# A two-layer decoder on one core: the context keys of the last cross attention computed inside the self attention before it

**Profile.** How to read it: one execution, slowest core, us unless ns; L and a number is a source line. 1 busy time by engine, 2 the same in 40 slices (tenths; PEclk the granted TensorE clock), 3 DMA queues, 4 the chain that set the end, 5 groups by cost and what they waited for, 6 DMA issues and landing times.

```text
span 714.9 us, 11767 instructions
## 1 busy us (share of the span) xinstructions
PE 638.3 (89%) x4640; PEld 481.6 (67%) x4644; DVE 408.4 (57%) x780; ACT 335.8 (47%) x625; POOL 162.9 (23%) x130
## 2 busy tenths in 40 slices
PE   7768889789868998869799999899999999999995
PEld 3547766554466554558569888788778867778862
DVE  1675446642587424565360138766777887777623
ACT  1544542343344323523453446666666754566520
POOL 1007630040000220000010000444354433345411
PEclk9978999999999999989999999999999999999998
DMA  8810030000011301910000510100000000000000
GB/s 266 296 59 2 2 118 1 2 1 0 1 60 24 97 17 47 229 20 2 1 1 1 138 39 1 59 1 2 1 1 1 2 1 16 16 1 2 1 0 31
DMA packets 29943, 27.84 MB, mean 39 GB/s; under 512 B 18368, under 2 KB 20160, under 8 KB 29888
## 3 DMA queue, kind: packets, MB, share of 16 engines
q1 hardware_dynamic: 29888, 27.08, 12.9%
HBM read 26.03 MB, written 1.05 MB: 38 GB/s over the span
## 4 chain that ended last, share of the span: by engine, by line
PE 71%; DVE 15%; ACT 8%; issue 4%; DMA 1%; POOL 1%; SPq 0%; POOLq 0%; ACTq 0%; DVEq 0%
PE psum L1272 13%; PE psum L1544 5%; PE psum L1511 4%; PE psum L1278 4%; PE psum L1280 4%; PE psum L1279 4%; PE psum L1299 3%; PE psum L1346 3%; DVE nmax L819 3%; PE psum L1339 3%; PE psum L1529 3%; PE psum L1348 2%; PE psum L1500 2%; PE psum L1530 2%; PE psum L1501 2%
## 5 line engine op out<-in xcount | busy, mean ns | idle before, releaser
L685 POOL TENSOR_TENSOR att<-att,xrden 128x768 f32<-128x768 f32 x64 | 93.9, 1467 | 189.0 <-DVE xrden L978 189.0
L1092 ACT ACTIVATE att<-psum 128x1536 f32<-128x1536 f32 x32 | 46.4, 1449 | 72.0 <-PE psum L1350 72.0
L698 POOL TENSOR_TENSOR stats<-stats,powers 128x1 f32<-128x1 f32 x24 | 16.8, 702 | 261.1 <-DVE stats L717 261.1
L970 DVE TENSOR_REDUCE xnb<-psum 128x1 f32<-128x768 f32 x64 | 61.0, 954 | 22.9 <-PE psum L1502 22.7
L1346 PE MATMUL psum<-att 96*128 96x256 bf16 (+1 forms) x256 | 60.2, 252 | 5.3 <-ACT att L1092 4.4
L1233 ACT ACTIVATE att<-psum,xnb 128x768 f32<-128x768 f32 x64 | 57.8, 903 | 11.7 <-DVE xnb L970 11.6
L1348 PE MATMUL psum<-npartT,tables 96*128 96x256 bf16 (+1 forms) x256 | 58.2, 249 | 0.0
L1272 PE MATMUL psum<-wts,xT 128*128 128x512 f32 x128 | 56.7, 595 | 0.0
L1511 PE MATMUL psum<-identf,att 128*128 128x128 f32 x384 | 52.6, 273 | 4.3 <-DVE wxqlow_b L987 4.2
L1023 ACT ACTIVATE att<-tmp 128x1536 bf16<-128x1536 f32 (+1 forms) x16 | 20.3, 1267 | 66.7 <-DVE vaug L786 40.4
L1350 PE MATMUL psum<-tables 128*128 128x128 bf16 x256 | 51.3, 223 | 0.0
(11 more groups left out here) (212 smaller groups left out, 1585.8 us busy)
## 6 DMA issues: line engine op xcount, KB each, us to landing
wts<-in_wxq SPq DMA_DIRECT2D x16, 144.0 KB, 2.6
wts<-in_wxo SPq DMA_DIRECT2D x4, 576.0 KB, 8.1
wts<-in_ctx SPq DMA_DIRECT2D x1, 2048.0 KB, 10.1
wts<-in_wo SPq DMA_DIRECT2D x2, 1024.0 KB, 9.5
wts<-in_wf SPq DMA_DIRECT2D x2, 1024.0 KB, 10.3
wts<-in_ctxT SPq DMA_DIRECT2D x1, 2048.0 KB, 7.7
wts<-in_wqkv SPq DMA_DIRECT2D x4, 384.0 KB, 5.6
xT<-in_xT SPq DMA_DIRECT2D x4, 256.0 KB, 4.7
```

The lines of the kernel that those rows point to most:

```text
L685: nc.gpsimd.tensor_tensor(v, v, xrden[:, u % 4:u % 4 + 1].to_broadcast([P, KEYS]), ALU.mult).then_inc(xnorm_ready, 1)
L970: V.tensor_reduce(xnb[:, u % 4:u % 4 + 1], ps[:, 0:KEYS], AX.X, ALU.max, negate=True).then_inc(xnb_ready, 1)
```

**Timings so far.**

| what | value |
|---|---|
| median of 3 runs | 716.86 us |
| the profiled execution, its span | 716.64 us, 714.9 us |
| TensorE / VectorE / ScalarE / GpSimd busy | 638.3 / 408.4 / 335.8 / 162.9 us |
| share of TensorE in the chain that ended last | 71% |
| mean granted TensorE clock | 0.976 |
| output products of tiles 0 and 1 (16 matmuls) | 288.93 us, for 7.11 us |
| first stack of the last batch on TensorE | 295.87 us |
| output products of tiles 2 and 3 (16 matmuls) | 358.21 us, for 7.11 us |

**Task.**

```python
x = _layernorm(x + _L1_attn_ref(x, ...))           # self attention, 32 heads of 16, causal
x = _layernorm(x + _L1_xattn_ref(x, ctx, ...))     # cross attention

def _L1_xattn_ref(latents, context, Wq, Wk, Wv, Wo):      # latents = x, context: 2 x 512 x 512
    H, KV, HD = (16, 4, 96)
    hidden = jnp.concatenate([context, latents], axis=1)
    q = (latents @ Wq.T)                                  # 16 heads of 96
    k = (hidden @ Wk.T)                                   # 4 key heads of 96
    v = (hidden @ Wv.T)
    attn = softmax(q k^T / sqrt(HD))
    return (attn v) @ Wo.T
```

**Modification.** The six `ctxK` steps and the splits that they read go into the last self attention's list. For that the rounded weights of the keys are first written to the space of `xlow` and copied to their old place later (`wmove`), and the rounded context moves out of the attention's memory into that of the query weights, one half of which is therefore loaded after the last context value. The output products of batch 0 come later in the list, those of batch 1 after seven of the eight `ctxV` steps.

```diff
-        "batch0x": [2, 3, 3, 4, 11, 14, 27, 28],
-        "batch1x": [2, 2, 5, 6, 13, 13, 17, 18],
+        "batch0x": [9, 9, 10, 10, 31, 32],
+        "context": [5, 5, 9, 11, 12, 15, 16, 20, 20, 26, 38],
+        "batch1x": [2, 9, 9, 9, 10, 10, 10, 10, 10, 10],
...
-    s += weave(attend, finish(1, 0) + each("xT", 0, 3), AFTER["batch0x"])
-    s += weave([("wsplit", 0)] + [("csplit", c) for c in range(DC)] + [("wsplit", 1)]
-               + [("ctxK", n, b) for b in range(B) for n in range(QC)]
-               + [("ctxV", b, i) for b in range(B) for i in range(CTX // P)], finish(1, 1) + each("xT", 1, 3),
-               AFTER["batch1x"])
+    attend = weave(attend, finish(1, 0), AFTER["batch0x"])
+    s += weave(attend, [("wsplit", 0)] + [("csplit", c) for c in range(DC)]
+               + [("ctxK", n, b) for b in range(B) for n in range(QC)], AFTER["context"])
+    s += weave([("wsplit", 1), ("wmove",)] + [("ctxV", b, i) for b in range(B) for i in range(CTX // P)],
+               each("xT", 0, 3) + finish(1, 1) + each("xT", 1, 3), AFTER["batch1x"])
...
-        wts, wxqlow_b, _, clow_r, wxqlow_a, _ = sb_then(
-            "wts", 52 * KB, ("wxqlow_b", 12 * KB), ("pad_wo", 8 * KB), ("clow", 16 * KB), ("wxqlow_a", 12 * KB),
-            ("pad_wa", 4 * KB))
+        wts, wxqlow_b, _, clow_r, chigh_r = sb_then(
+            "wts", 52 * KB, ("wxqlow_b", 12 * KB), ("pad_wo", 8 * KB), ("clow", 16 * KB), ("chigh", 16 * KB))
...
+        whigh_ctx = xlow_r[:, 0:6 * KB].rearrange("p (c n) -> p c n", c=DC)
...
+            filled(sp, ("proj", 1, NT - 1))
+            w(ctxT, chunks("ctxT"), "ctxT")
+            queries_part(1)
+
             filled(sp, ("ctxV", B - 1, CTX // P - 1))
+            queries_part(0)
             filled(sp, ("out", 1, NT - 1))
...
+                elif k == "wmove":
+                    act.wait_ge(whigh_ready, 1)
+                    A.activation(whigh[0], whigh_ctx.bitcast(F32), ACT.Copy).then_inc(wmoved, 1)
```

More of the change, by code:

```diff
@@ L81 @@
         "ahead2": [0, 1, 1, 1, 1, 1, 1, 1, 1, 1, 1, 1, 1, 2, 2, 5, 7, 7, 8],
[5 rows of a table removed]
+        "batch1": [2, 3, 4, 4, 6, 6, 6, 11, 13, 13, 13, 16, 16, 18, 18, 21, 24, 24, 25, 27, 30, 30, 31, 32, 32,
+        32, 33, 34, 34],
+        "ahead3": [0, 1, 1, 1, 1, 1, 1, 1, 1, 1, 1, 1, 1, 1, 2, 3, 6, 7, 8],
+        "batch0x": [9, 9, 10, 10, 31, 32],
+        "context": [5, 5, 9, 11, 12, 15, 16, 20, 20, 26, 38],
+        "batch1x": [2, 9, 9, 9, 10, 10, 10, 10, 10, 10],
         "queries": [2, 4, 4, 4],
@@ L313, in plan_psum @@
         else:
-            assert k in ("wsplit", "csplit", "wqsplit", "rope", "shift", "ksplit", "vsplit", "qsplit", "xexp", "xout",
+            assert k in ("wsplit", "wmove", "csplit", "wqsplit", "rope", "shift", "ksplit", "vsplit", "qsplit", "xexp", "xout",
                          "xbar", "ffnb", "quant", "norm", "split1", "split2", "gate", "ctxq"), k
@@ L355, in decoder_kernel @@
         wxq = [weight(at, XH * XD, DC // 2) for at in (36, 0)]
-        wxqlow = [w[:, :].rearrange("p (c n) -> p c n", c=DC // 2) for w in (wxqlow_a, wxqlow_b)]
+        wxqlow = [w[:, :].rearrange("p (c n) -> p c n", c=DC // 2) for w in (chigh_r[:, 0:12 * KB], wxqlow_b)]
         ctxT = weight(20, B * CTX)
@@ L369, in decoder_kernel @@
         wlow = [khigh_r[:, i * 6 * KB:(i + 1) * 6 * KB].rearrange("p (c n) -> p c n", c=DC) for i in range(2)]
-        att, chigh_r, klow_r, vlow_r, end_r = sb_then(
-            "att", 76 * KB, ("chigh", 16 * KB), ("klow", 24 * KB), ("vlow", 18 * KB), ("end", 18 * KB))
+        att, vlow_r, mid_r, klow_r, end_r = sb_then(
+            "att", 76 * KB, ("vlow", 18 * KB), ("mid", 14 * KB), ("klow", 24 * KB), ("end", 20 * KB))
         chigh = chigh_r[:, :].rearrange("p (c n) -> p c n", c=DC)
-        qhigh, qlow = (chigh_r[:, i * 4 * KB:(i + 1) * 4 * KB].rearrange("p (i h t) -> p i h t", i=2, h=XG)
+        qhigh, qlow = (mid_r[:, i * 4 * KB:(i + 1) * 4 * KB].rearrange("p (i h t) -> p i h t", i=2, h=XG)
                        for i in range(2))
@@ L378, in decoder_kernel @@
         klow = klow_r[:, :].rearrange("p (k n) -> p k n", k=XKV)
-        xprob = att[:, 8 * KB:14 * KB].rearrange("p (i k) -> p i k", i=2)
+        xprob = att[:, 26 * KB:32 * KB].rearrange("p (i k) -> p i k", i=2)
         qstack = att[:, 0:16 * KB].bitcast(BF16).rearrange("p (h t) -> p h t", h=H)
@@ L385, in decoder_kernel @@
         outT = att[:, 68 * KB:76 * KB].rearrange("p (g t) -> p g t", g=NG)
-        kT = att[:, 16 * KB:40 * KB].rearrange("p (k n) -> p k n", k=XKV)
-        vx = att[:, 40 * KB:58 * KB].rearrange("p (i n) -> p i n", i=B * KT)
+        kT = att[:, 32 * KB:56 * KB].rearrange("p (k n) -> p k n", k=XKV)
+        vx = att[:, 0:18 * KB].rearrange("p (i n) -> p i n", i=B * KT)
         vlow = vlow_r[:, :].rearrange("p (i n) -> p i n", i=B * KT)
@@ L403, in decoder_kernel @@
         xheadT = [r[:, :].rearrange("p (c t) -> p c t", c=QC) for r in
-                  (att[:, 14 * KB:14 * KB + QC * P], att[:, 73 * KB:73 * KB + QC * P],
-                   att[:, 73 * KB + QC * P:76 * KB], bias[:, 6 * KB:6 * KB + QC * P])]
+                  [att[:, 71 * KB + i * QC * P:71 * KB + (i + 1) * QC * P] for i in range(3)]
+                  + [bias[:, 6 * KB:6 * KB + QC * P]]]
+        whigh_ctx = xlow_r[:, 0:6 * KB].rearrange("p (c n) -> p c n", c=DC)
         phigh, plow = ([r[:, :].rearrange("p (i j t) -> p i j t", i=KT, j=2) for r in pair] for pair in
@@ L466, in decoder_kernel @@
         sq_ready = sem("sq_ready")
+        wmoved = sem("wmoved")
         whigh_ready, wsplit_ready = sem("whigh_ready"), sem("wsplit_ready")
@@ L613, in _ @@
             w(wxv, chunks("wxv"), "wxk")
-            w(wa1, chunks("wa1"), "wa1")
-            w(wb1, io["wb1"], "wa1")
             w(rw[:, :, :], chunks("rw"), "route")
@@ L620, in _, with queries_part @@
             w(bf1, row("bf1"), "bf1")
-            filled(sp, ("proj", 1, NT - 1))
-            w(ctxT, chunks("ctxT"), "ctxT")
-            for i in range(2):
+            def queries_part(i):
                 for g in range(XKV):
@@ L637, in _ @@
             w(wf1, chunks("wf1"), "wf1")
+            w(wa1, chunks("wa1"), "wa1")
+            w(wb1, io["wb1"], "wa1")
             for t in range(NT):
@@ L913, in _ @@
                     if t == 0:
+                        dve.wait_ge(wmoved, 1)
+                        for n in range(QC - 2, QC):
+                            filled(dve, ("ctxK", n, B - 1))
                         dve.wait_ge(xres_ready, max(xres_rank[("xT", 2, i)] for i in range(NT)))
@@ L923, in _ @@
                     dve.wait_ge(whigh_ready, i + 1)
-                    V.tensor_tensor(wlow[i], (wxk, wxv)[i], whigh[i].bitcast(F32), ALU.subtract).then_inc(wsplit_ready, 1)
+                    V.tensor_tensor(wlow[i], (wxk, wxv)[i], (whigh_ctx, whigh[1])[i].bitcast(F32), ALU.subtract).then_inc(wsplit_ready, 1)
                 elif k == "csplit":
@@ L1168, in _ @@
                         arrived(act, "wxk")
+                        released(act, ("proj", 1, NT - 1))
+                    else:
                         filled(act, ("values", 1, B - 1, NG - 1))
-                    A.activation(whigh[i], (wxk, wxv)[i], ACT.Copy).then_inc(whigh_ready, 1)
+                    A.activation((whigh_ctx, whigh[1])[i], (wxk, wxv)[i], ACT.Copy).then_inc(whigh_ready, 1)
+                elif k == "wmove":
+                    act.wait_ge(whigh_ready, 1)
+                    A.activation(whigh[0], whigh_ctx.bitcast(F32), ACT.Copy).then_inc(wmoved, 1)
                 elif k == "csplit":
@@ L1174, in _ @@
                         arrived(act, "ctxT")
-                        filled(act, ("probs", 1, B - 1, NG - 1))
                     A.activation(chigh[:, c, :], ctxT[:, c, :], ACT.Copy).then_inc(chigh_ready, 1)
@@ L1460, in _ @@
                     rows, cols = slice(n * P, (n + 1) * P), slice(b * CTX, (b + 1) * CTX)
-                    give(split_product(take(st)[:, 0:CTX], [(whigh[0][:, c, rows], wlow[0][:, c, rows],
+                    give(split_product(take(st)[:, 0:CTX], [(whigh_ctx[:, c, rows], wlow[0][:, c, rows],
                                                                 chigh[:, c, cols], clow[:, c, cols]) for c in range(DC)]), st)
```

**Predicted.** The prediction took TensorE as the bound from 300 to 408 us. It set 11 us recovered in the attention against 8 us given back, 3 us net, for 714 us, range 705 to 722.

**Outcome.** The changed kernel takes 723.88 us (median of four runs, 722.28 to 726.59) beside 716.39 us for the kernel before (four runs too, 713.69 to 717.71). The changed kernel is slower.

The account below looks back on a forecast made before the run.

Parts of the forecast that it names:

- 11 us recovered: Last self attention: the six context-key products placed where TensorE waits win back 11 us of idle time and clock.
- 8 us of idle time and 3 us of clock: From 300 to 354 us: about 8 of 11.9 us idle filled, and 3 of roughly 4 us clock loss won back.
- The splits are no saving.: Splits ran under output products before; moved, they put 4.6 us of context subtraction on VectorE, ahead of stack copies and row maxima.
- The prediction's 3 us: After the head transposes: TensorE waits for the last tile's splits, no longer followed at once by batch 0's output products; 3 us.
- A bare tail of 5 us.: Before the latent keys: batch 1's residual, statistics, norm, transposition and split stand bare after nearly all context values, costing 5 us.
- 8 us given back: 3 us waiting for the last tile's splits in the attention, plus 5 us of bare tail before the latent keys.
- 3 us in hand: Whole kernel: net gain of 3 us, from 11 us recovered and 8 us given back, for 714 us.
- The other side that the prediction named: Splits stall row maxima, output products lengthen the stage: 5 us recovered, 10 given back, 722 us; chance of slower 0.23.

**Why the prediction was wrong.**

**The main cause.** The change put the output products of batch 1 behind all eight context value products. The residual, norm, transposition and split that follow them then stand bare ahead of the latent keys (the tail): TensorE has nothing else to do, and the latent keys start at the lower clock. With these output products put back ahead of the context values, and the splits of the query weights moved behind the latent keys, the ratio to the kernel before fell from 1.0118 to 1.0031: 7.4 of the 9.1 us lost between the head transposes of batch 0 and the last query product came back. The idle time that the keys were to fill in exchange came to 2.7 us and not to the forecast 11.

**Why the order could not simply stay as it was.** The rounded context lies where half of the query weights belong, so that half is loaded only after the last context value. With the output products early and the query splits left ahead of the latent keys, ScalarE waited 10.12 us for that load while finished latent keys stood in PSUM uncopied; the latent keys took 16.8 us and not 7.5 us, and the kernel took 726.02 us, a ratio of 1.0177 to the kernel before. The Trainium skill, page "TensorE: Matmul & The Clock Gate", section "Architectural detail: the array is 16× 32×32, not 1× 128×128", says that ScalarE and VectorE take their queues strictly in order. The trace agrees, as the copies of the finished latent keys came only after the waiting split, at 411.16 us. The late output products hide the load, and the price is the tail; the splits of the query weights behind the latent keys avoid both.

**"11 us recovered" in the attention.** This is the step that failed. The prediction took 8 us of idle time and 3 us of clock as recovered by the six key products, for it added up the idle time from 300 to 354 us and the lower clock there and counted most of both as room. With the keys put back behind the attention, and nothing else changed, the attention (from the first head transpose of batch 0 to its last value product) took 71.4 us; with them it takes 85.0 us. So 16.3 us of keys added 13.6 us, and 2.7 us were absorbed. The reason is their place: they need the splits first, and the first key product runs at 319.79 us, 36.3 us into the attention. Up to there TensorE idles 10.9 us with the keys in the attention and 10.9 us without; behind it 3.2 us with them and 6.9 us without; 2.8 us of the difference is a single wait for the row maxima. Even filled whole, these 6.9 us are less than the 11. Nor did the keys win back any clock: with or without them the granted clock is 0.91 in the first part and 1.00 in the second. Over the whole attention it did rise, from 0.93 to 0.96, but it is 0.95 with the keys behind the attention, so the rise came with the other moves. TensorE's idle time in the attention was 13.6 us before the change, is 17.8 us with all of the change but the keys, and 14.1 us with the keys too: about as much was opened as was filled.

**"The splits are no saving."** True, but the sum had no term for what they cost: moved into the attention, the splits and the later output products lengthened it by some 3.0 us (71.4 us without the keys, against 69.4 us before less about 1.0 us for two tiles' transpositions that moved out). The prediction's 3 us stood there for another reason, the output products of batch 0 no longer covering a wait. That the size fits is luck: with these products put back behind the head transposes TensorE still idled 6.6 us up to the first row maximum (6.95 us in the changed kernel, 3.89 us before), the attention grew by another 4.8 us and the kernel took 731.93 us. The remainders on VectorE are a part of it: without nearly all of them the attention became 1.9 us shorter, but the time, 722.42 us, was not to be told from the changed kernel's. How the rest divides between ScalarE's rounding copies and the other moves stays open.

**"A bare tail of 5 us."** The mechanism was right and the term too small. The latent keys themselves took 9.4 us in place of 7.5 us, since the granted clock was 0.73 from 402 to 408 us and 0.56 from 408 to 412 us. With the 5.8 us that early output products of batch 1 took off between the last attention value and the latent keys (39.0 us became 33.2 us), the tail was worth 7.7 us.

**The sum.** 11 us recovered and 8 us given back was to be 3 us in hand. Measured: 2.7 us recovered; 3.0 us for splits and reordering in the attention, 7.7 us for the tail and some 1.1 us elsewhere between attention and queries given back: 9.1 us lost. Of the 12 us between the two, 8.3 us are the recovery and 2.7 us the tail. The other side that the prediction named (5 us recovered, 10 us given back, 722 us, by splits that stall the row maxima) was nearly what happened, but it got the smaller chance.

**What to carry to other kernels.**

Idle time added up over a stretch is not yet room: mark the place from which the moved work can run, and count only the idle time behind it. Here the moved products needed copies and splits first, and by then 10.9 of 14.1 us had passed; count these copies and splits too, on the engines that the gaps wait for. When a buffer moves, look for what can now be loaded only later, and follow that load through the queue of the engine that waits for it: here the late load forced either the order that made the loss or another place for the splits that read it. Work that used to lie over a latency chain (output product, norm, transposition, split) is worth as much as that chain when it is moved away, and the lower clock behind it on top: 5.8 and 1.9 us here.

**What the runs showed of the hardware.**

The granted clock fell after short waits: in the tail of the changed kernel no single idle of TensorE is longer than 2.43 us (then 0.33 and 1.61 us, with transpositions between), and yet the latent keys ran at a spacing of 0.43 us, the level of 1.2 GHz, up to 411.5 us, and at 0.23 us, that of 2.4 GHz, after it. In the run without most remainders it fell as well during the context values, behind a wait of 1.6 us (0.92 over them); the changed kernel has a wait of the same length at the same place and keeps 1.00, so the length of one wait did not decide it.
